# The last sums of a routed expert layer: other engines for the sums, another order of loads, residuals and moments

**Trace summary.** How to read it: one execution, slowest core, us unless ns; L and a number is a source line. 1 busy time by engine, 2 the same in 40 slices (tenths; PEclk the granted TensorE clock), 3 DMA queues, 4 the chain that set the end, 5 groups by cost and what they waited for, 6 DMA issues and landing times.

```text
span 560.9 us, 11857 instructions
## 1 busy us (share of the span) xinstructions
PE 516.0 (92%) x3614; PEld 395.7 (71%) x3614; DVE 418.4 (75%) x1065; ACT 343.8 (61%) x704; POOL 314.8 (56%) x342
## 2 busy tenths in 40 slices
PE   8977979999999999888989999989999999999992
PEld 3844445646564645345878888879999899999882
DVE  4978868887878785768864764757888876666876
ACT  3442766687669665776645345547887776666552
POOL 4832642583257321532377777715767688877663
PEclk9988999999999999999999999989999999999997
DMA  8551762445144524061024643658999988888983
GB/s 304 165 151 59 220 191 65 132 140 173 53 122 151 174 78 151 2 209 57 12 80 142 241 148 111 225 180 222 215 246 233 203 144 134 152 131 171 273 227 157
DMA packets 67916, 87.54 MB, mean 156 GB/s; under 512 B 6608, under 2 KB 59408, under 8 KB 67856
## 3 DMA queue, kind: packets, MB, share of 16 engines
q1 hardware_dynamic: 53408, 67.48, 38.8%
q0 software_dynamic: 14016, 18.92, 18.3%
q10 hardware_dynamic: 432, 0.39, 0.2%
HBM read 35.25 MB, written 38.73 MB: 132 GB/s over the span
## 4 chain that ended last, share of the span: by engine, by line
PE 30%; DMA 9%; DVE 6%; POOL 3%; issue 2%; ACT 2%; SPq 1%; POOLq 0%; ACTq 0%; DVEq 0%
PE gate_ps L2219 8%; DMA acc_dram<-yout,row_of 7%; PE y_ps L2242 5%; PE y_ps L2190 5%; PE gate_ps L1095 4%; PE up_ps L1095 4%; PE m_ps L2139 2%; DMA added<-acc_dram 1%; DMA ring<-acc_dram 1%; PE up_ps L2230 1%; PE up_ps L2231 1%; POOL fmrs L1583 1%; POOL acc_dram L1619 1%; POOL total L1639 1%; PE m_ps L2107 1%
## 5 line engine op out<-in xcount | busy, mean ns | idle before, releaser
L1619 POOL DMA_INDIRECT acc_dram<-yout,row_of x76 | 117.9, 1552 | 53.1 <-ACT yout L1764 26.6
L816 DVE TENSOR_REDUCE nmax<-a_ps 128x2 f32<-128x768 f32 (+3 forms) x88 | 96.2, 1120 | 15.7 <-PE a_ps L984 15.3
L679 ACT ACTIVATE probs<-a_ps 128x1024 f32<-128x1024 f32 (+1 forms) x96 | 81.5, 883 | 30.9 <-PE a_ps L1009 26.1
L571 POOL TENSOR_SCALAR_AFFINE_SELECT probs<-probs 128x256 f32<-128x256 f32 (+1 forms) x96 | 47.2, 501 | 87.8 <-ACT probs L679 87.6
L2219 PE MATMUL gate_ps<-w_all,rxT_hi 128*128 x316 | 77.5, 327 | 1.7 <-DVE rxT_lo L1974 0.9
L1607 POOL DMA_INDIRECT xs_dram<-xrow,idx x64 | 66.7, 1042 | 20.1 <-issue 16.7
L2242 PE MATMUL y_ps<-w_all,hT_hi 128*128 x237 | 57.2, 310 | 0.7 <-DVE hT_lo L2024 0.7
L979 PE MATMUL a_ps<-KTt,QT 96*128 96x128 bf16 (+3 forms) x256 | 50.7, 309 | 5.9 <-ACT probs L679 1.8
L2012 DVE TENSOR_TENSOR h<-rsilu,gate_ps 128x176 f32<-128x176 f32 x79 | 26.5, 335 | 37.4 <-ACT rsilu L1749 36.9
L2219 PEld LDWEIGHTS gate_ps<-w_all,rxT_hi 128*128 128x128 f32 x316 | 51.8, 188 | 3.4 <-issue 2.7
L1009 PE MATMUL a_ps<-QT,KTt 99*128 99x512 bf16 (+3 forms) x256 | 47.9, 301 | 4.7 <-DVE nmax L816 1.7
(11 more groups left out here) (345 smaller groups left out, 1368.9 us busy)
## 6 DMA issues: line engine op xcount, KB each, us to landing
xin<-xs_dram SPq DMA_DIRECT2D x79, 136.5 KB, 3.5
xs_dram<-zeros SPq DMA_DIRECT2D x7, 1365.0 KB, 7.1
w_all<-in_wex_dram SPq DMA_DIRECT2D x16, 480.0 KB, 4.1
KTt<-parts SPq DMA_DIRECT2D x42, 128.0 KB
QT<-parts SPq DMA_DIRECT2D x39, 128.0 KB
acc_dram<-zeros SPq DMA_DIRECT2D x6, 640.0 KB, 8.1
ring<-acc_dram SPq DMA_DIRECT2D x18, 128.0 KB, 3.9
acc_dram<-yst SPq DMA_DIRECT2D x4, 512.0 KB, 2.6
```

The costliest lines, as they stand in the source:

```text
L571: pool.affine_select(out=pr, in_=pr, pattern=[[0, nh], [1, P]], compare_op=ALU.is_ge, fill=0.0, base=0, channel_multiplier=-1).then_inc(ma ...
L679: nc.scalar.activation(dst, src, ACT.Exp, scale=float(DH) ** -0.5).then_inc(a_act, 1)
L816: nc.vector.tensor_reduce(nmax[:, i, h:h + nh].rearrange("p (b h) -> p b h", h=hb), src, AX.X, ALU.max, negate=True).then_inc(a_dve, 1)
L1619: pool.indirect_dma_start(out=acc[a][:, :], out_offset=bass.IndirectOffsetOnAxis(ap=row_of[:, p:p + 1].bitcast(mybir.dt.uint32), axis=0), ...
```

**Old kernel.**

| | before |
|---|---|
| median of 3 runs (561.6 to 564.93) | 563.65 us |
| profiled execution, its own time | 562.65 us |
| its span | 560.9 us |
| TensorE busy in the span | 516.0 us, 92% |
| VectorE | 418.4 us, 75% |
| ScalarE | 343.8 us, 61% |
| GpSimd | 314.8 us, 56% |
| VectorE from 548 to 561 us | 8.31 of 13 us |
| GpSimd in the same stretch | 4.22 of 13 us |

**Reference program.**

```python
x = L0_attn_x                                   # (4, 512, 256)
x = x + layernorm(attention(layernorm(x), Wq, Wk, Wv, Wo))
x = x + layernorm(ffn(layernorm(x)))            # this change: the sum, norm and residual
# ffn: 16 experts, 4 of them for each token, and a shared expert
topk_w, topk_idx = top_k(softmax(x @ gate_w.T), 4)
out = shared(x) * sigmoid(x @ shared_gate_vec.T)
for e in experts:
    out = out + (silu(x @ gate_e.T) * (x @ up_e.T)) @ down_e.T * combine[:, e]
```

**Patch.** The loads of tiles 12 to 15 from sums 1 and 2 are issued first, then tiles 9 to 11 of all three, then 12 to 15 from sum 0. Tiles 6 and 7 go from TensorE to GpSimd, which adds 6, 7 and 9, with the first two roots between them; tile 10 goes from GpSimd to VectorE. VectorE takes the steps of the groups in another order: the first two residuals come ahead of the third group's moments, and the moments of both last groups ahead of the third residual.

```diff
@@ -45,7 +45,7 @@
 ZPAGES, ZACC, ZEROS = 10, 5, 17
 NEG = -1e30
 FINAL = (PARTS[0].stop * P * K - E) // P + E - 1
-EARLY, RING, KEPT, HELD = 9, 5, 4, 6
+EARLY, RING, KEPT, HELD = 9, 5, 4, 8
 SPARED = 3
 FIRST_AT = (69, 70, 72, 73, 75, 78)
 SECOND_AT = (71, 72, 73, 74, 77, 79)
@@ -1461,10 +1461,9 @@
         def kept(i):
             return (m_ps, m_ps, up_ps, up_ps)[i][:, 1 - i % 2 if i < 2 else i % 2, D:2 * D]
 
-        BY_PE = {6: 2, 7: 2, 12: 3, 13: 3, 14: 4, 15: 4}
-        BY_POOL = {9: 4, 10: 6}
-        pe_places = dict(zip(BY_PE, [gate_ps[:, 0, k * D:(k + 1) * D] for k in range(2)]
-                             + [y_ps[:, j, :] for j in range(TB)]))
+        BY_PE = {12: 1, 13: 1, 14: 2, 15: 2}
+        BY_POOL = {6: 4, 7: 6, 9: 8}
+        pe_places = dict(zip(BY_PE, [y_ps[:, j, :] for j in range(TB)]))
 
         def summed(i):
             if i < KEPT:
@@ -1560,9 +1559,10 @@
                 to = added[:, a - 1] if a else total
                 sp.dma_start(to[:, tiles, :], by_lanes(acc[a])[:, tiles, :]).then_inc(landed, 16)
 
-            for a in range(ACCS):
-                load_rest(a, slice(EARLY, PARTS[0].stop), rest_in)
             for a in (1, 2, 0):
+                if a == 0:
+                    for b in range(ACCS):
+                        load_rest(b, slice(EARLY, PARTS[0].stop), rest_in)
                 sp.wait_ge(y_added[a], 16 * len(range(a, PAGES - SPARED, ACCS)))
                 load_rest(a, PARTS[1], total_in[a])
             for g, tiles in enumerate(GROUPS):
@@ -1629,16 +1629,21 @@
                 pool.tensor_tensor(rs[:, tiles], rs[:, tiles], power[:, 0:tiles.stop - tiles.start],
                                    ALU.pow).then_inc(y_root, 1)
 
+            def added_by_pool(i, n):
+
+                if i < EARLY:
+                    pool.wait_ge(early_in[i % RING], 16 * ACCS * (i // RING + 1))
+                else:
+                    pool.wait_ge(rest_in, 16 * ACCS)
+                for a in range(1, ACCS):
+                    pool.tensor_tensor(summed(i), summed(i), part_of(i, a), ALU.add).then_inc(pool_wrote, 1)
+                    pool.wait_ge(pool_wrote, n + a)
+
+            added_by_pool(6, 2)
             final_root(0)
+            added_by_pool(7, 4)
             final_root(1)
-            n = 2
-            for i in BY_POOL:
-                pool.wait_ge(rest_in, 16 * ACCS)
-                for a in range(1, ACCS):
-                    n += 1
-                    pool.tensor_tensor(total[:, i, :], total[:, i, :], part_of(i, a), ALU.add).then_inc(pool_wrote, 1)
-                    pool.wait_ge(pool_wrote, n)
-
+            added_by_pool(9, 6)
             for g in range(2, len(GROUPS)):
                 final_root(g)
 
@@ -1958,7 +1963,7 @@
 
             def look(i):
 
-                if i < HELD:
+                if i < HELD and i not in BY_POOL:
                     dve.wait_ge(kept_summed, i + 1)
                 nc.vector.bn_stats(stats[:, i, :], summed(i)).then_inc(c_step, 1)
 
@@ -2037,15 +2042,18 @@
                 if p in SECOND_AT[KEPT:]:
                     add_second(SECOND_AT.index(p))
 
-            def gathered(g):
-
-                tiles = GROUPS[g]
-                for i in range(max(tiles.start, KEPT), tiles.stop):
+            def looked(tiles):
+
+                for i in tiles:
                     if i in BY_PE:
                         dve.wait_ge(pe_summed, BY_PE[i])
                     if i in BY_POOL:
                         dve.wait_ge(pool_wrote, BY_POOL[i])
                     look(i)
+
+            def variance(g):
+
+                tiles = GROUPS[g]
                 dve.wait_ge(c_step, tiles.stop)
                 for i in range(tiles.start, tiles.stop):
                     ins = nc.vector.bn_aggr(mv[:, i, :], stats[:, i, :])
@@ -2078,21 +2086,28 @@
                                         ALU.add).then_inc(y_out, 1)
 
             owns()
-            gathered(0)
-            gathered(1)
+            variance(0)
+            looked((4, 5))
             shifted(0)
+            looked((6, 7))
+            variance(1)
+            dve.wait_ge(r_down, PAGES)
             added_up(8)
+            finish(0)
             shifted(1)
+            finish(1)
             added_up(11)
-            gathered(2)
-            finish(0)
+            added_up(10)
+            looked((8, 11, 10, 9))
+            variance(2)
             shifted(2)
-            finish(1)
-            gathered(3)
-            gathered(4)
+            looked((12, 13))
+            variance(3)
+            looked((14, 15))
+            variance(4)
             shifted(3)
+            shifted(4)
             finish(2)
-            shifted(4)
             finish(3)
             finish(4)
 
@@ -2257,11 +2272,6 @@
                                          yout[:, (PAGES - SPARED + k) % YOUT, :],
                                          start=k == 0 and n % 2 == 0, stop=False, skip_group_check=True)
 
-            for i in (6, 7):
-                pe.wait_ge(early_in[i % RING], 16 * ACCS * (i // RING + 1))
-                for a in (1, 2, 0):
-                    ins = identity(i, a, a == 1, a == 0)
-                ins.then_inc(pe_summed, 1)
             spared()
             for a in (1, 2, 0):
                 pe.wait_ge(total_in[a], 16)
```

**Forecast.** VectorE's order of work was taken to bound the end after the last page; its reordered steps, with residuals ending near 559.7 against 558.5 us and bunched stores, summed to about 1.4 us later: 565.0 us, range 562.7 to 567.2.

**Effect.** Slower: a run takes 0.54% more time than it did.

The changed kernel took 566.93 us (median of 21 runs) and the kernel before 563.5 us (21 runs): a ratio of 1.0054, 95% interval 1.0035 to 1.0073, which is 2.0 to 4.1 us slower. One of the 21 runs of the changed kernel took 642.6 us at a mean granted clock of 0.747; the ratio leaves it out, and without it the median is 566.53 us. The profiled execution took 567.06 us, its span is 565.3 us against 560.9.

What follows compares the result with a forecast made beforehand.

Steps and rivals of the forecast that it cites:

- the last stores: End of the span: the last three stores bunch, behind residuals that end near 559.7 us against 558.5.
- GpSimd beside VectorE at the end of the pages: After the last page: GpSimd, at about 0.8 us an addition, ends tile 6 near 539.5 and the first root near 540.5.
- the shape of VectorE's new order: VectorE's tail: idle while ScalarE scales for 2.0 us, four additions of 0.42 us, third variance to 552.6 from 549.1.
- the loads and TensorE: Tail: loads of tiles 9 to 11 land near 546.8, before 544.2; TensorE's last sums can start sooner, buying nothing.
- The other side: GpSimd runs its roots in 0.7 and additions in 0.73 us, giving 563.5 us; chance of over 0.5% faster 0.11.

**Why the prediction named the right side and half the size.**

What it said: a slowdown of about 1.4 us, to 565.0 us, range 562.7 to 567.2, most likely within 0.5%. Measured were 566.93 us and 0.54% more (0.35 to 0.73), just beyond the half per cent. The range held it by 0.3 us, though the sum lacked a term of 1.25 us (the first of the steps below); that is luck in part.

**The main cause, as the runs show it.** The change made the stretch from the last page's silu to the end of the span 2.98 us longer (29.09 against 26.11), which agrees with the timed runs (0.54% is 3.0 us). It took the end off the loads of tiles 9 to 11 and GpSimd's sums of tiles 9 and 10, and put it on VectorE's own queue of work: VectorE's instructions are about 16.7 us of the chain that ended last, where they were 6.4. In the traces GpSimd's sums of tiles 6 and 7 are the larger part: they slow VectorE's last early additions and comparisons and hold back the second group's moments. With TensorE doing them again the stretch was 1.72 us shorter, and put alone into the kernel before they made it 1.76 us longer. The other 1.26 us stay with VectorE's new order, tile 10's two additions on VectorE and the loads; 0.70 of them lie in the last stores, which start closer together.

The new orders of loads and of VectorE, put in alone, made the stretch 1.58 us longer, but by another way: GpSimd, which there still added tiles 9 and 10, had its loads 3.2 us later after the silu, and 0.72 us are again the stores. In the changed kernel the same loads cost nothing. The timed runs weigh the two parts otherwise: 0.20% for the sums alone (-0.10 to 0.50) and 0.68% for the orders alone (0.35 to 1.01). So the split between them is shown by single traces and not by the times.

- **Missed: GpSimd beside VectorE at the end of the pages.** The prediction had tile 6 summed at 539.5 and the first root at 540.5, 5.7 us after the last page's silu, as if VectorE's steps ahead of the first variance kept their lengths. GpSimd began tile 6 at 2.0 us after the silu, beside these steps, and the first root ended 6.94 us after it. While GpSimd adds, VectorE's additions with two operands in SBUF took 0.97 us instead of 0.41 to 0.45, and in other runs its three comparisons took 2.28 and 3.12 us instead of 1.28. In all five kernels in which GpSimd summed tile 6 the first aggregation came 4.95 to 5.75 us after the silu, in the three others 3.91 to 3.93. The Trainium skill, "GPSIMD Engine Reference", section "Specifications", says that GpSimd shares its SBUF interfaces with VectorE and that they contend when a VectorE instruction has two SBUF inputs or runs in a mode with two ports. The 0.97 us against 0.45 agrees for two inputs. The prediction had used this slowdown in one direction only, for GpSimd's root of 1.86 us.
- **Right: the shape of VectorE's new order.** It foresaw that VectorE would stand idle about 2 us while ScalarE scales (2.14 measured), that four additions would take 1.7 us (1.79), and that the third variance would come 3.5 us later: with GpSimd's sums left on TensorE it came 2.94 us later, and in the changed kernel 4.69. It foresaw 7.1 us from the end of that variance to the last residual's end; it took 6.97, where it had been 9.35 before, since no early residuals are left behind it.
- **Mis-sized: the last stores.** It said that they bunch, and gave them about 0.2 us of the sum (1.4 in all, 1.2 of it for the last residual). From the last residual's end to the end of the span went 2.41 to 2.43 us in the three kernels with the old order and 3.06 to 3.13 in the five with the new one: 0.67 us. Together, 1.4 + 1.25 of the late aggregation (5.18 us after the silu against 3.93) + 0.5 of the stores is 3.15 us, about the 2.98 of the traces.
- **Right in effect: the loads and TensorE.** It said that TensorE's last sums could start sooner and that this alone buys nothing. They were done later, 17.61 us after the silu against 16.27, since its 24 products with the matrices of ownership took 7.02 us instead of 5.34; it cost nothing, as VectorE read them 2.7 us after that. It put the landing of tiles 9 to 11 at 546.8, 12.0 us after the silu; GpSimd had them at 12.66. With the loads put back alone the stretch from the silu to the end stayed at 29.13 us. That holds only beside VectorE's new order: with VectorE's order put back alone, 1.57 us of waiting for these loads appeared and ate the gain (29.06).
- **The other side did not come about.** It was said that GpSimd, less disturbed, would run its roots in 0.7 us and its additions in 0.73. The third root did fall from 1.86 to 1.02 us and the last from 1.67 to 0.69, but they came behind a third variance 4.7 us late, and tile 6's two additions took 2.16 us.

What stays open: the timed differences between the variants are too small for their intervals, so the split rests on one trace of each kernel, and with the orders alone the times show some 2.2 us more than the trace. The two parts put in alone make 3.34 us; both together, with tile 10 left on GpSimd, made 2.71, so they overlap by some 0.6 us, and how they do was not followed up. VectorE's slowdown beside GpSimd and its wait for the sum of tile 7 were not separated by a run, and neither were VectorE's new order and the bunched stores.

**What to carry to other kernels.**

Before giving GpSimd work that a third engine did, look at what VectorE does in those same microseconds: here two additions on GpSimd cost VectorE 1.0 to 1.8 us on the path to the end, where TensorE did the same sums without slowing it. Undoing the parts of a change one by one can show nothing for two of them, as here for the order of the loads and that of VectorE (29.13 and 29.06 us against 29.09); put parts alone into the old kernel as well, and look which chain ended last there: there the late loads, which cost nothing in the changed kernel, lay on it, and the two orders alone cost 1.6 us. And a late step that is moved forward on an engine in order brings the wait for its input along: count the wait, not only the work.

**What the runs showed of the hardware that was not expected.**

VectorE instructions with one tensor operand can suffer from GpSimd too: the three comparisons of 128x512 f32 took 1.28 us alone and 1.44 to 3.12 us partly or wholly beside GpSimd's additions of 128x256 f32, at the most 2.4 times as long, as with the additions (0.97 against 0.41). Not all do: beside GpSimd's sum of tile 7, from 543.14 us on, the moments of a tile took 0.41 us as ever (543.80), and beside that of tile 6 so did a subtraction with one operand in PSUM (538.50).

TensorE pays as well, by its clock. The stretches of the 24 products with the matrices of ownership, before and then changed (columns: stretch, us, busy us and instructions of PE, PEld, DVE, ACT, POOL, granted clock, DMA share, GB/s):

```profile
...
540.40:545.60 5.20, 5.20 (x25) 4.37 (x23) 3.59 (x14) 3.51 (x8) 2.45 (x4) 1.00 1.01 378
...
```

```profile
...
541.60:548.50 6.90, 6.88 (x25) 5.84 (x26) 5.05 (x18) 2.53 (x6) 3.54 (x4) 0.76 0.96 363
...
```

Before, TensorE came to them straight from tiles 6 and 7 at a granted clock of 1.00, the level of 2.4 GHz, and they took 5.34 us. After the change it had stood idle for 1.70 us, waiting for the late comparisons, the clock granted in the stretch was 0.76 on average, so part of it at 1.2 GHz, and they took 7.02 us. With waits of 1.34 to 2.81 us ahead of them they took 6.84 to 8.40 us, at mean granted clocks of 0.64 to 0.79, in the four other kernels with tile 6 on GpSimd, and 5.34 at 1.00 in the two with it on TensorE. It cost nothing here, since VectorE read these sums 2.7 us after they were done.
